# Seventeen matmuls of zeros into free PSUM banks in a fused four-stage kernel

## The diff under test

Seventeen pieces `0.S.warm.0` to `0.S.warm.16` stand in TensorE's list. Each is one matmul of a 128x128 block of zeros with 128x512 zeros (bfloat16) into a bank, with no reader. Four come before the second sequence's projections are through, six more between the pieces of the scan up to `0.A.turn.0`, two in stage A of sequence 0, one before `1.S.sum.7`, three behind it and straight ahead of `0.B.turn.1`, and the last in the attention of sequence 0. A warm piece waits like any other for its bank; the piece that takes the bank after it doesn't wait for anything on the bank's account.

```diff
@@ ORDER_TEXT["pe"]
-        0.P.bcproj@2 0.P.b_turn@1 0.P.xproj@2 0.P.dtproj@0 1.P.bcproj@2 0.S.spread.0 1.P.xproj@3
-        0.S.spread.1 1.P.dtproj@2 1.P.b_turn@3 0.S.spread.3 0.S.sum.0@0 0.S.spread.4 0.S.sum.1 0.S.sum.2
+        0.P.bcproj@2 0.P.b_turn@1 0.P.xproj@2 0.P.dtproj@0 1.P.bcproj@2 0.S.spread.0 0.S.warm.0@3
+        0.S.warm.1@0 0.S.warm.2@1 1.P.xproj@3 0.S.warm.3@0 0.S.spread.1 1.P.dtproj@2 1.P.b_turn@3
+        0.S.spread.3 0.S.sum.0@0 0.S.spread.4 0.S.sum.1 0.S.sum.2 0.S.warm.4@1 0.S.warm.5@2 0.S.spread.6
+        0.S.warm.6@2 0.S.scales.0@2 0.S.sum.3 0.S.spread.7 0.S.sum.4 1.S.spread.0 0.S.warm.7@2 0.S.sum.5
+        0.S.sum.6 0.S.scales.1@2 0.S.warm.8@1 1.S.spread.2 0.S.scales.2@1 0.S.sum.7 1.S.sum.0@2
+        1.S.spread.4 0.S.warm.9@3 0.A.turn.0@3 1.S.sum.1 0.A.ffn.0.0@0 0.A.ffn.0.1@3 0.A.ffn.0.2@1
+        1.S.spread.6 0.A.ffn.0.3@0 0.A.ffn.0.4@3 0.A.ffn.0.5@1 1.S.sum.2 1.S.sum.3 0.S.warm.10@3
+        0.A.ffn.0.6@0 0.A.ffn.0.7@1 1.S.sum.4 1.S.sum.5 0.A.down.0.0.0@1 0.A.down.0.0.1 0.A.down.0.0.2
+        0.S.warm.11@4 0.A.down.0.0.3 0.A.down.0.1.0@0 0.A.down.0.1.1 0.A.down.0.1.2 0.A.down.0.1.3 1.S.sum.6
-        1.S.sum.6 1.S.sum.7 0.B.turn.1@1 0.B.k@6 1.A.turn.0@0 0.B.q@4 0.B.v@1 1.A.ffn.0.0@2 1.A.ffn.0.1@3
+        0.S.warm.12@3 1.S.sum.7 0.S.warm.13@6 0.S.warm.14@3 0.S.warm.15@6 0.B.turn.1@1 0.B.k@6 1.A.turn.0@0
...
+        0.B.ptrans.2.0@3 1.B.k@6 1.B.q@1 0.B.pv.0@0 0.B.ptrans.2.1@2 0.S.warm.16@7 0.B.rd.0@6
...
@@ await_bank
-                signal, count = freed(*before)
-                signal.wait(nc.tensor, j, count)
+                if before[0] != "warm":
+                    signal, count = freed(*before)
+                    signal.wait(nc.tensor, j, count)
@@ piece of the tensor engine
-                if kind in ("xproj", "bcproj"):
+                if kind == "warm":
+
+                    pb = take(j, "S", kind, *at)
+                    nc.tensor.matmul(pb[:], warm[:, 0:P], warm[:], start=True, stop=True)
+                elif kind in ("xproj", "bcproj"):
```

More of the change, by code:

```diff
@@ L46 @@
     "pe": """
-        0.P.bcproj@2 0.P.b_turn@1 0.P.xproj@2 0.P.dtproj@0 1.P.bcproj@2 0.S.spread.0 1.P.xproj@3
-        0.S.spread.1 1.P.dtproj@2 1.P.b_turn@3 0.S.spread.3 0.S.sum.0@0 0.S.spread.4 0.S.sum.1 0.S.sum.2
-        0.S.spread.6 0.S.scales.0@2 0.S.sum.3 0.S.spread.7 0.S.sum.4 1.S.spread.0 0.S.sum.5 0.S.sum.6
-        0.S.scales.1@2 1.S.spread.2 0.S.scales.2@1 0.S.sum.7 1.S.sum.0@2 1.S.spread.4 0.A.turn.0@3 1.S.sum.1
-        0.A.ffn.0.0@0 0.A.ffn.0.1@3 0.A.ffn.0.2@1 1.S.spread.6 0.A.ffn.0.3@0 0.A.ffn.0.4@3 0.A.ffn.0.5@1
@@ L52 @@
-        1.S.sum.2 1.S.sum.3 0.A.ffn.0.6@0 0.A.ffn.0.7@1 1.S.sum.4 1.S.sum.5 0.A.down.0.0.0@1 0.A.down.0.0.1
-        0.A.down.0.0.2 0.A.down.0.0.3 0.A.down.0.1.0@0 0.A.down.0.1.1 0.A.down.0.1.2 0.A.down.0.1.3
-        1.S.sum.6 1.S.sum.7 0.B.turn.1@1 0.B.k@6 1.A.turn.0@0 0.B.q@4 0.B.v@1 1.A.ffn.0.0@2 1.A.ffn.0.1@3
-        1.A.ffn.0.2@1 1.A.ffn.0.3@6 1.A.ffn.0.4@5 1.A.ffn.0.5@0 0.B.score.0.0@2 0.B.score.0.1@7
-        0.B.score.0.2@1 1.A.ffn.0.6@4 0.B.score.1.0@3 1.A.ffn.0.7@5 0.B.score.1.1@2 0.B.score.1.2@0
@@ L57 @@
[L57 to L71, removed]
@@ L72 @@
-        1.C.down.1.1.0@6 1.C.down.1.1.1 1.C.down.1.1.2 1.C.down.1.1.3
+        0.P.bcproj@2 0.P.b_turn@1 0.P.xproj@2 0.P.dtproj@0 1.P.bcproj@2 0.S.spread.0 0.S.warm.0@3
[3 more added lines that the diff above has]
+        0.S.sum.6 0.S.scales.1@2 0.S.warm.8@1 1.S.spread.2 0.S.scales.2@1 0.S.sum.7 1.S.sum.0@2
@@ new lines @@
+        0.B.q@4 0.B.v@1 1.A.ffn.0.0@2 1.A.ffn.0.1@3 1.A.ffn.0.2@1 1.A.ffn.0.3@6 1.A.ffn.0.4@5 1.A.ffn.0.5@0
+        0.B.score.0.0@2 0.B.score.0.1@7 0.B.score.0.2@1 1.A.ffn.0.6@4 0.B.score.1.0@3 1.A.ffn.0.7@5
+        0.B.score.1.1@2 0.B.score.1.2@0 1.A.down.0.0.0@6 1.A.down.0.0.1 0.B.score.2.0@7 0.B.ptrans.0.0@5
+        1.A.down.0.0.2 1.A.down.0.0.3 1.A.down.0.1.0@4 1.A.down.0.1.1 1.A.down.0.1.2 0.B.ptrans.0.1@3
+        0.B.ptrans.0.2@2 1.A.down.0.1.3 0.B.ptrans.1.0@2 0.B.score.2.1@4 0.B.score.2.2@5
@@ new lines @@
+        0.B.score.3.0@0 0.B.ptrans.1.1@2 0.B.score.3.1@7 1.B.turn.1@6 0.B.ptrans.1.2@1 0.B.score.3.2@4
+        0.B.ptrans.2.0@3 1.B.k@6 1.B.q@1 0.B.pv.0@0 0.B.ptrans.2.1@2 0.S.warm.16@7 0.B.rd.0@6
+        0.B.ptrans.2.2@7 0.B.ptrans.3.0@2 0.B.ptrans.3.1@5 0.B.ptrans.3.2@4 1.B.score.0.0@3 1.B.score.0.1@7
+        0.B.rd.1@5 1.B.score.0.2@6 0.B.pv.1@4 1.B.score.1.0@2 1.B.v@0 1.B.score.1.1@3 1.B.score.1.2@4
+        1.B.ptrans.0.0@6 1.B.ptrans.0.1@1 1.B.score.2.0@7 1.B.ptrans.0.2@5 1.B.ptrans.1.0@0 1.B.score.2.1@3
@@ new lines @@
+        1.B.ptrans.1.1@2 1.B.score.2.2@1 0.B.out_proj@0 1.B.score.3.0@6 1.B.rd.0@2 1.B.ptrans.1.2@3
+        1.B.score.3.1@4 1.B.score.3.2@0 1.B.pv.0@5 1.B.ptrans.2.0@7 1.B.ptrans.2.1@3 0.C.turn.2@6
+        1.B.ptrans.2.2@4 1.B.ptrans.3.0@2 1.B.ptrans.3.1@1 1.B.ptrans.3.2@3 0.C.ffn.1.0@6 1.B.rd.1@2
+        0.C.ffn.1.1@7 0.C.ffn.1.2@4 0.C.ffn.1.3@6 1.B.pv.1@5 0.C.ffn.1.4@7 1.B.out_proj@5 0.C.ffn.1.5@0
+        0.C.ffn.1.6@3 0.C.ffn.1.7@6 1.C.turn.2@2 0.C.down.1.0.0@7 0.C.down.1.0.1 1.C.ffn.1.0@3 1.C.ffn.1.1@6
@@ L73 @@
+        1.C.ffn.1.2@4 1.C.ffn.1.3@0 1.C.ffn.1.4@2 0.C.down.1.0.2 1.C.ffn.1.5@5 1.C.ffn.1.6@0 0.C.down.1.0.3
+        1.C.ffn.1.7@1 0.C.down.1.1.0@2 0.C.down.1.1.1 0.C.down.1.1.2 0.C.down.1.1.3 1.C.down.1.0.0@0
+        1.C.down.1.0.1 1.C.down.1.0.2 1.C.down.1.0.3 1.C.down.1.1.0@6 1.C.down.1.1.1 1.C.down.1.1.2
+        1.C.down.1.1.3
     """,
```

## The program it belongs to

```python
x = _layernorm(x + selective_scan(x))        # stages P and S: 16 states, B, C and delta projected from x
x = _layernorm(x + ternary_ffn(x))           # stage A: hidden = silu(x Wu') * (x Wg'), weights rounded to -1, 0, 1 times a scale
x = _layernorm(x + window_attention(x))      # stage B: 16 heads of 16, windows of 64 keys back
x = _layernorm(x + ffn(x))                   # stage C: silu(gate) * up, 1024 hidden

def step(h, inp):                            # selective scan
    dA_t, dBu_t, C_t = inp
    h = dA_t * h + dBu_t
    y_t = jnp.einsum('bdn,bn->bd', h, C_t)
    return (h, y_t)

qkv = x @ w_qkv.T                            # the attention projection
scores = jnp.einsum('bhncd,bhnkd->bhnck', qc, kc) * SCALE
attn = jax.nn.softmax(jnp.where(mask[None, None], scores, -jnp.inf), axis=-1)
return o.transpose(0, 2, 1, 3).reshape(B, S, E) @ w_out.T
```

## The kernel as it stood

| | before |
|---|---|
| time, median of 3 runs | 186.64 us |
| the profiled execution, span of its slowest core (core 4) | 184.1 us |
| span of the fastest core in it (core 7) | 181.0 us |
| PE busy | 153.7 us (83%), 1122 matmuls |
| DVE / ACT / POOL busy | 143.6 / 124.9 / 96.1 us |
| mean granted TensorE clock, core 4 | 0.907 |
| mean granted TensorE clock, the other cores | 0.924 to 0.944 |
| chain that ended last, by engine | PE 57%, POOL 19%, issue 9%, DVE 8%, ACT 5% |

### Its profile

One profiled execution on the slowest core, in us unless ns is written; L12 is line 12 of the kernel. 1 busy time (PEld: TensorE's weight loads), 2 busy tenths in 40 slices (PEclk: granted clock), 3 DMA queues, 4 the chain that ended last, 5 costly groups with the idle time before them and its releaser, 6 DMA issues.

```text
span 184.1 us, 3315 instructions; the slowest of 8 cores (181.0 to 184.1 us)
## 1 busy us (share of the span) xinstructions
PE 153.7 (83%) x1122; PEld 132.3 (72%) x1122; DVE 143.6 (78%) x276; ACT 124.9 (68%) x323; POOL 96.1 (52%) x73
## 2 busy tenths in 40 slices
PE   7775376856959598866999999999999999999990
PEld 2334255635949597756997888877869989999990
DVE  0159999997798899978689889897896727478973
ACT  2179689996978889405889989999996642553100
POOL 7302999999899698971078400218910092200031
PEclk9999957655587969997999999999999999999999
DMA  5379959799523279800000000000000000000011
GB/s 112 78 131 146 291 81 275 191 191 294 213 84 91 84 154 334 309 0 4 0 0 2 5 0 0 4 0 0 4 2 0 4 2 0 4 0 0 4 51 63
DMA packets 8672, 14.74 MB, mean 80 GB/s; under 512 B 784, under 2 KB 4560, under 8 KB 8656
## 3 DMA queue, kind: packets, MB, share of 16 engines
q1 hardware_dynamic: 8656, 14.54, 29.6%
HBM read 13.94 MB, written 0.59 MB: 79 GB/s over the span
## 4 chain that ended last, share of the span: by engine, by line
PE 57%; POOL 19%; issue 9%; DVE 8%; ACT 5%; POOLq 1%; DVEq 0%; ACTq 0%
PE ps L1036 27%; POOL hs L495 10%; PE ps L1138 8%; PE ps L1185 6%; PE ps L1210 3%; PE ps L1172 3%; POOL th L495 3%; PE ps L1174 3%; PE ps L1173 3%; PE ps L1013 2%; ACT ps L742 2%; PE ps L1105 1%; POOL hs L486 1%; POOL rstd L688 1%; DVE hs L486 1%
## 5 line engine op out<-in xcount | busy, mean ns | idle before, releaser
L742 ACT ACTIVATE ps<-delta,A_neg 128x255 f32<-128x255 f32 x64 | 27.1, 462 | 3.8 <-DVE hs L873 3.0
L873 DVE TENSOR_TENSOR_SCAN hs<-ps,hs 128x512 f32<-128x512 f32 x24 | 28.3, 1208 | 1.3 <-POOL hs L486 1.3
L1066 PE MATMUL ps<-ident,hs 128*128 128x128 f32 x96 | 19.1, 364 | 8.0 <-POOL hs L495 7.7
L813 ACT ACTIVATE P<-ps,nb 128x128 f32<-128x128 f32 (+1 forms) x64 | 24.5, 411 | 1.2 <-DVE nb L976 1.0
L688 POOL TENSOR_TENSOR rstd<-var_eps,half_neg 128x2 f32<-128x2 f32 (+1 forms) x10 | 6.4, 636 | 33.0 <-DVE var_eps L896 32.7
L1066 PEld LDWEIGHTS ps<-ident,hs 128*128 128x128 f32 x96 | 15.8, 191 | 10.7 <-POOL hs L495 10.3
L538 POOL TENSOR_TENSOR Kx<-k_parts,head 128x1024 fp32r<-128x1024 f32 x6 | 11.4, 1895 | 19.6 <-DVE k_parts L948 15.0
L924 DVE SCALAR_TENSOR_TENSOR th<-th,ps 128x256 f32<-128x256 f32 x32 | 12.9, 414 | 9.1 <-ACT gate L771 7.6
L495 POOL TENSOR_TENSOR hs<-hs,cs 128x1024 f32<-128x1024 f32 x7 | 16.5, 2363 | 0.5 <-DVE hs L873 0.3
L976 DVE TENSOR_REDUCE nb<-ps 128x2 f32<-128x384 f32 (+1 forms) x24 | 13.9, 595 | 2.3 <-PE ps L1174 2.3
L486 POOL TENSOR_TENSOR hs<-du,bs 128x1024 f32<-128x1024 f32 x4 | 9.5, 2372 | 11.0 <-DVE hs L486 11.0
(11 more groups left out here) (176 smaller groups left out, 532.2 us busy)
## 6 DMA issues: line engine op xcount, KB each, us to landing
cs<-bc_rows SPq DMA_DIRECT2D x8, 256.0 KB, 6.1
gate<-bc_rows SPq DMA_DIRECT2D x8, 256.0 KB, 6.5
bs<-bc_rows SPq DMA_DIRECT2D x6, 256.0 KB, 6.4
w_raw<-wupT SPq DMA_DIRECT2D x1, 1024.0 KB, 12.0
w_raw<-wgateT SPq DMA_DIRECT2D x1, 1024.0 KB, 7.8
w_raw<-wdownT SPq DMA_DIRECT2D x1, 1024.0 KB, 12.1
w_gate<-wgT SPq DMA_DIRECT2D x1, 1024.0 KB, 10.4
w_up<-wuT SPq DMA_DIRECT2D x1, 1024.0 KB, 12.5
```

Of the source, the lines that this page charges most:

```text
L742: last = act.activation(dA[g % len(dA)][:, h, 1:], delta[j][:, h, 1:], ACT.Exp, scale=A_neg[:, h, i:i + 1])
L813: last = act.activation(dst, bank(j, "B", kind, u, b)[:, n * wid:(n + 1) * wid], ACT.Exp, bias=nb[:, u % 2, q, h:h + 1], accum_out=den[:, ...
L873: dve.tensor_tensor_scan(flat, dA[(j * NS + i) % len(dA)].rearrange("p h t -> p (h t)"), flat, 0.0, ALU.mult, ALU.add).then_inc(scn.sem, 1)
L1066: last = nc.tensor.matmul(y[:, t * D + h * P:t * D + (h + 1) * P], hs_slots[(j * NP + n) % STATES][:, m, h, t * P:(t + 1) * P], ident[:], ...
```

## A guess before measuring

The scan was taken to bound the kernel to about 82 us, then TensorE from the first attention projection. Gain 1.6 less 0.2 is 1.4 us, cut to 1.3 off 186.64: 185.3 us, between 183.6 and 187.0 us.

## Timing with the edit

New time over old: 0.9869, so faster.

| | before | after |
|---|---|---|
| time, median | 186.56 us (4 runs) | 184.15 us (4 runs) |
| ratio | | 0.9869, 95% interval 0.9832 to 0.9905 |
| profiled execution, span of its slowest core | 184.1 us (core 4) | 182.6 us (core 0) |
| spans of its eight cores | 181.0 to 184.1 us | 180.3 to 182.6 us |
| PE busy | 153.7 us, 1122 matmuls | 153.0 us, 1139 matmuls |

The kernel became 2.4 us faster.

The account below looks back on a forecast made before the run.

Parts of the forecast that it names:

- the main mechanism: At the first attention projection, matmuls of zeros in TensorE's idle time hold the clock; core 4 gains 1.4 us net.
- The price of a fall of the clock at the projection: First attention projection on core 4: 12 matmuls at the 1.2 GHz level, with the turn behind them, cost 1.6 us.
- The turn, 0.2 us later: Before the turn: three matmuls, 0.66 us together, in a gap of 0.49 us start it about 0.2 us later.
- The matmuls placed earlier: In TensorE's idle time beside the scan: may lift stage A's clock, up to some 0.5 us, or delay a sum as much.
- The discount for the slowest core: Whole kernel: core 1, at 183.7 us with full clock, lets only part be seen, so 1.3 us instead of 1.4.
- The rival: Turn to projection: idle time stays, clock falls, three matmuls of 0.45 us delay the turn 0.9 us: 187.5 us; slower overall: 0.12.

## Afterwards

### Why the prediction was right or wrong

**What was predicted.** 185.3 us, 1.3 us off, because the clock would hold at the first attention projection. Measured were 184.15 us, 2.4 us off (ratio 0.9869, interval 0.9832 to 0.9905), and 184.21 us against 186.17 us in a second measurement (0.9894). The direction and the main mechanism were right. The forecast fell 1.1 us short of the first measurement, and of its terms the cost of the turn had the wrong sign, while the gain of the earlier matmuls may have been put too low.

**The main cause.** Three matmuls of zeros, 512 columns each, between the last state sum and the turn of the attention's input keep TensorE at the 2.4 GHz level through the idle time around the turn. With these three alone the clock held on all eight cores as well, so the one before the sum was not needed there. Before, five of eight cores fell to 1.2 GHz as the projection started and had 99.1 to 99.3 us from its start to their end; the three that didn't fall had 97.8 us. After, all eight have 97.7 to 97.8 us; on the slowest core the first 12 matmuls of the projection took 2.90 us before and 1.67 us after. With only these three and the one before the sum the kernel took 185.49 us against 186.97 us (ratio 0.9893); with only the other thirteen it took 186.67 us (0.9990) and the clock fell on six of eight cores. With all seventeen in place but one column wide it took 186.56 us (0.9971), and the clock fell on seven: the places and waits don't do it, the length of the matmuls does. The Trainium skill, page "TensorE: Matmul & The Clock Gate", section "What's actually happening", says that the throttled clock is the engine's default state and that activity is what releases it. These traces agree, with matmuls of zeros as the activity: with full-length ones behind the last sum 1 core of 35 fell, without them 18 of 24.

How much of the 2.4 us this cause explains is known for the mean of the cores alone. Between the two profiled executions the mean span fell by 1.7 us, of which 0.94 lie behind the projection's start and 0.11 between the turn and that start. Another 0.65 lie ahead of stage A, and no run shows that the change brings them.

**The price of a fall of the clock at the projection, put at 1.6 us.** Right: the two values of the span behind the projection differ by 1.3 to 1.6 us. From there on TensorE carries the chain and is hardly idle, so the loss stays to the end.

**The turn, 0.2 us later.** This step failed. Three matmuls at 0.22 us were set against an idle time of 0.49 us, but that idle time is counted from the modelled end of the last sum, 1.09 us after its start. In the change the first of the three starts 0.92 to 0.93 us after the sum's first matmul and the turn 0.65 to 0.66 us after that, 1.58 us after the sum's start as before the change. The turn still starts 0.05 to 0.06 us after the end of the normalisation that it needs. So the gap was 0.65 us, three matmuls fill it, and three more there delayed the turn by 0.64 us. Instead of 0.2 us lost, 0.1 us was won: from the turn's start to the projection's start it is 2.27 us before and 2.16 us after. With all seventeen one column wide it is 2.16 us too on seven of eight cores, though the clock fell, and with only the thirteen it is 2.27 us or more, so it comes from the places and not from the clock. The code offers the reason, which was not tried by itself: the projection was the first piece in bank 6 and waited on the scan's counters, and now a warm piece has done that wait ahead of it.

**The matmuls placed earlier, put at about nothing.** Perhaps too low, and only where those around the last sum stand beside them. On one chip the mean core span fell by 2.02 us with all seventeen and by 1.37 us with the three before the turn alone, 0.65 us less (4 and 6 executions, with mean spans of 180.6 to 181.2 and 181.3 to 182.3 us). Part of this is seen: with full clock the way from the first turn of stage A to the turn of stage B takes 27.69 us, and where the clock falls in it 0.9 to 1.4 us more. In the three profiles that have the thirteen this happened on 3 of 24 cores, and in the four that don't have them full-length on 13 of 32; a mean of 0.17 against 0.43 us a core. That would explain about 0.26 us, if so few profiles are enough. The rest of the 0.65 us stays open, and so does why the thirteen alone brought the mean core span down by only 0.06 us; six falls of eight at the projection, against five of eight before, may hide what they win.

**The discount for the slowest core.** Core 1 of the kernel before came to 183.7 us with its clock at full, and so the gain was cut, from 1.4 to 1.3 us. The reading was fair: what remains in the change is of that kind. In its first profile the slowest core, 0, has lost nothing to the clock from the turn on. It started stage A late, with its first turn at 55.03 us against 52.74 to 53.51 us on the others, and its chain ran through a load of a raw weight block:

```profile
32.21 13.31 DMA w_raw<-wdownT
```

This load took 10.7 to 13.3 us over the cores of that profile, and 11.6 to 14.1 us in the kernel before, where core 1 had the 14.1 us and started stage A last of all (its first turn at 55.96 us, the others at 52.82 to 54.84 us). This is also where the 0.65 us ahead of stage A belong. In the mean of the eight cores the load took 12.4 us before and 11.5 us in that profile, and the first turn came at 54.00 and 53.35 us. With only the thirteen the load took 12.7 us and the turn came at 54.25 us; with only the three before the turn it was 11.8 and 53.68 us. Over these four profiles the start of stage A goes with the load, and nothing shows that the matmuls of zeros shorten it. Whether that part of the profiled gain is luck stays open, as the mean core span fell by 2.02 us over the four executions of the second measurement too.

**The rival**, a clock that falls all the same behind matmuls of 0.45 us each, 187.5 us. It didn't come about in 16 cores profiled with the change, where each of the three took 0.21 us. With only the three before the turn and the one before the sum, one core of eight still fell, the one on which they left 0.74 us of idle time before the turn.

### What to carry to other kernels

Where a stretch bound by another engine hands over to one bound by TensorE, look at the granted clock of the first matmuls behind it on every core, and price the fall by the two values that the rest of the span takes, not by one core alone. A few full-length matmuls of zeros in the idle time just ahead may hold the clock at no cost, as long as they end before the input of the next real piece; each beyond the gap is paid in full, here 0.21 us. Size the gap from the starts of the matmuls before it rather than from their shown ends. A filler may also take over a bank wait that the piece behind it would otherwise make on the critical path, which was seen here together with the fillers and not tried by itself.

### What the runs showed of the hardware

The clock can fall after the work has come back. On core 3 of the kernel before, the first matmuls of the projection came 0.12 us apart behind the first one, and from the fifth on they came 0.20 to 0.21 us apart:

```profile
84.10 0.36 PE L1036 MATMUL ps<-x_hi,w_qkv_lo 128*128 128x256 f32 x1 [1.61 <-DVE x_lo L910]
84.29 0.28 PE L1036 MATMUL ps<-x_lo,w_qkv_hi 128*128 128x256 f32 x1
84.41 0.28 PE L1036 MATMUL ps<-x_hi,w_qkv_hi 128*128 128x256 f32 x1
84.53 0.31 PE L1036 MATMUL ps<-x_hi,w_qkv_lo 128*128 128x256 f32 x1
84.65 0.41 PE L1036 MATMUL ps<-x_lo,w_qkv_hi 128*128 128x256 f32 x1
84.85 0.41 PE L1036 MATMUL ps<-x_hi,w_qkv_hi 128*128 128x256 f32 x1
```

TensorE had no idle time between 84.10 us and the fall, so the place where the cost is seen is not the place to look for idle time. And the same program falls on some cores and not on others: in the kernel before, cores 0, 3, 4 and 5 fell and cores 1, 6 and 7 did not, with the same three gaps of 1.25 to 1.30, 0.49 and 1.61 to 1.62 us. Between 75 us and the projection no gap was longer than 1.62 us on any of the eight.

In one of ten executions of the kernel with six matmuls before the turn, three cores took 769 us and two 479 us while the other three took 181.0 to 182.5 us. The page of the slowest core shows what a matmul of line 1194 took there, 1038 ns in the mean against 275 ns in the kernel before (its line 1185):

```profile
PE 761.0 (99%) x1129; PEld 618.5 (80%) x1129; DVE 147.3 (19%) x276; ACT 129.4 (17%) x323; POOL 94.7 (12%) x73
...
L1194 PE MATMUL ps<-ident,P 128*128 128x128 f32 x96 | 67.9, 1038 | 0.0
```

The other engines are busy about as long as in the kernel before (DVE 147.3 against 143.6 us, ACT 129.4 against 124.9 us), and the granted clock in the records reads 1.00. So a record of 1.00 doesn't prove full speed. In the kernel before it also reads 1.00 while the eight matmuls of the start take 3.60 us, 0.45 us each, where the same matmul takes 0.21 us later in the change. The Trainium skill, page "TensorE: Matmul & The Clock Gate", section "Seeing it yourself", warns that the clock gate's records have been unreliable on trn2 and that the gate has been seen stuck at a quarter of the clock for over 50 us. Here the projection matmuls of core 0 came 0.64 us apart around 300 us, against 0.12 us at full clock, which is slower still than a quarter; whether it is the same thing the records can't show. The execution was left out of every comparison of times, and nothing ties it to the edit.
